# Attention pipeline: half of the value products in front of the next block's last pair of projections, the value projection behind them

**Profile.** The page is one execution under the profiler, slowest core; times in us unless marked ns, Lnnn a source line. Parts: engine busy times, 40 slices in busy tenths (PEclk is TensorE's granted clock), DMA queues, the critical chain, the costliest instruction groups (busy, mean ns, idle before and its releaser), DMA issues.

```text
span 790.0 us, 11654 instructions
## 1 busy us (share of the span) xinstructions
PE 654.9 (83%) x4451; PEld 622.9 (79%) x4451; DVE 489.4 (62%) x1009; ACT 328.0 (42%) x709; POOL 291.9 (37%) x337
## 2 busy tenths in 40 slices
PE   4998956999999869499898989799997433899995
PEld 4998836999999859388887888798887433899994
DVE  5667654566748568177877683918635651577773
ACT  4454422535435342647451515052232200767661
POOL 0124451537355553031526260602501362044444
PEclk9999976999999979699999999999998855999998
DMA  8354319800000002000100000000300036345632
GB/s 284 102 154 131 110 23 300 158 1 1 1 1 1 1 1 75 6 1 1 55 1 1 2 1 1 1 1 0 134 0 1 1 120 228 145 156 171 240 104 64
DMA packets 30520, 54.92 MB, mean 70 GB/s; under 512 B 5538, under 2 KB 22690, under 8 KB 29186
## 3 DMA queue, kind: packets, MB, share of 16 engines
q1 hardware_dynamic: 28082, 46.71, 19.2%
q0 software_dynamic: 2384, 7.49, 2.6%
HBM read 38.42 MB, written 15.77 MB: 69 GB/s over the span
## 4 chain that ended last, share of the span: by engine, by line
PE 52%; DVE 20%; issue 14%; POOL 7%; DMA 4%; ACT 3%; SPq 1%; POOLq 0%; ACTq 0%; DVEq 0%
PE ps L1361 9%; PE ps L1362 9%; PE ps L1363 9%; PE ps L1521 8%; PE ps L1551 7%; DVE t_rope L880 5%; PE ps L1505 5%; DVE work_a L759 1%; POOL out L686 1%; DVE s_att L896 1%; DVE soft_small L904 1%; DVE xn_rows L810 1%; DVE soft_small L899 1%; POOL wff_lo L566 1%; DMA w_even<-in_wexp 1%
## 5 line engine op out<-in xcount | busy, mean ns | idle before, releaser
L596 POOL TENSOR_TENSOR a_lo<-work_b,a_hi 128x384 fp32r<-128x384 f32 x64 | 70.9, 1115 | 75.1 <-ACT a_hi L1174 75.0
L1521 PE MATMUL ps<-s_att,v_spread 128*128 128x96 f32 x512 | 64.1, 289 | 19.9 <-issue 10.9
L1521 PEld LDWEIGHTS ps<-s_att,v_spread 128*128 128x128 f32 x512 | 63.1, 205 | 20.7 <-issue 20.7
L1361 PE MATMUL ps<-wtok_hi,xa_hi 128*128 128x256 f32 x192 | 59.6, 310 | 10.0 <-DVE xa_lo L716 8.4
L1505 PEld LDWEIGHTS ps<-q_att,k_spread 128*128 128x128 f32 x512 | 66.7, 203 | 1.5
L1181 ACT ACTIVATE work_b<-ps,vecs 128x384 f32<-128x384 f32 x64 | 37.2, 581 | 69.4 <-DVE work_b L833 27.9
L1505 PE MATMUL ps<-q_att,k_spread 128*128 128x96 f32 x512 | 65.7, 285 | 0.0
L839 DVE TENSOR_TENSOR work_b<-work_b 128x384 f32<-128x384 f32 x60 | 38.0, 634 | 32.6 <-ACT work_b L1181 32.6
L1361 PE MATMUL ps<-wff_hi,a_hi 128*128 128x256 f32 x192 | 54.3, 283 | 2.8 <-POOL a_lo L596 2.8
L1362 PE MATMUL ps<-wtok_lo,xa_hi 128*128 128x256 f32 x192 | 54.8, 285 | 0.0
L1363 PE MATMUL ps<-wtok_hi,xa_lo 128*128 128x256 f32 x192 | 54.8, 285 | 0.0
(11 more groups left out here) (248 smaller groups left out, 1945.9 us busy)
## 6 DMA issues: line engine op xcount, KB each, us to landing
xs<-zero_row SPq DMA_DIRECT2D x2, 3072.0 KB, 24.3
x_raw<-in_x SPq DMA_DIRECT2D x11, 512.0 KB, 3.5
w_even<-in_wexp SPq DMA_DIRECT2D x4, 1024.0 KB, 6.8
w_even<-in_wexp SPq DMA_DIRECT2D x8, 512.0 KB, 5.4
w_odd<-in_wexp SPq DMA_DIRECT2D x4, 1024.0 KB, 6.4
rest_rows<-xs SPq DMA_DIRECT2D x8, 387.0 KB, 3.5
xs_rows<-xs SPq DMA_DIRECT2D x8, 384.0 KB, 4.1
wtok_raw<-in_wtok SPq DMA_DIRECT2D x4, 512.0 KB, 5.5
```

The costliest lines, as they stand in the source:

```text
L596: nc.gpsimd.tensor_tensor(al[:, c % 4, :], accB[:, c % 4, :], ah[:, c % 4, :].bitcast(F32), ALU.subtract).then_inc(FB["lo_ready"], 1)
L1361: mm(dst, w[0], x[0], start=first, stop=False, skip_group_check=mixed)
L1521: ins = mm(ps[:, 4 + 2 * n + hp, b * 96:(b + 1) * 96], vC[:, 4 * q + b, hp * P:(hp + 1) * P], src, start=True, stop=True)
```

**Old kernel.**

| | before |
|---|---|
| median of three runs | 793.74 us (791.64 to 794.18) |
| profiled execution, its own time | 791.79 us |
| its span in the profile | 790.0 us |
| mean granted TensorE clock | 0.922 |
| busy, whole span | PE 83%, DVE 62%, ACT 42%, POOL 37% |
| the attention blocks | about 292 to 623 us of the span |
| busy in 340 to 385 us (45 us) | PE 41.38, DVE 39.70, ACT 20.72, POOL 15.26 us |
| one rope multiply on VectorE (L880) | 537 ns mean, 112 of them; a rope of block 1 took 1.88 us |
| one turn (L909), as the chain of waits has it | 0.63 us |
| eviction of the turned router input (L1295) | 0.82 us |

**Computes.**

```python
def _L1_attn_ref(x, Wqkv, Wproj, bproj):          # 16 heads of 16
    qkv = (x @ Wqkv.T).reshape(B, T, 3, H, hd).transpose(2, 0, 3, 1, 4)
    q, k, v = (qkv[0], qkv[1], qkv[2])
    q = q * cos + _rotate_half(q) * sin
    k = k * cos + _rotate_half(k) * sin
    ...
    attn = jax.nn.softmax(scores, axis=-1)
    y = jnp.einsum('bhqk,bhkd->bhqd', attn, v)
    y = y.transpose(0, 2, 1, 3).reshape(B, T, C)
    return y @ Wproj.T + bproj

def _attention(x, wq, wk, wv, wo):                # 16 query heads of 64, 4 key heads
    q = (x @ wq).reshape(b, t, HQ, K)
    k = (x @ wk).reshape(b, t, HKV, K)
    v = (x @ wv).reshape(b, t, HKV, V)
    ...
    p = jax.nn.softmax(scores, axis=-1)
    out = jnp.einsum('bghtT,bThv->btghv', p, v).reshape(b, t, HQ * V)
    return out @ wo

h = x + _attention(_rmsnorm(x, g1), wq, wk, wv, wo)
return h + _moe(_rmsnorm(h, g2), router_w, router_b, w1, w2, w3)
```

**Change tried.** TensorE's list in `body`: all pairs of projections but the last stay in front; then the first half of the value products, the last pair, the second half of the value products, the value projection, and the router's turn. The list for VectorE and GpSimd changes only where the next block has two pairs: "rope 1" goes behind "turn 0" and "turn 1". ScalarE's list is as it was.

```diff
@@ -171,8 +171,10 @@
 
     first = [("rope", 0), ("sum", 0), ("weigh", 0), ("sum", 1), ("weigh", 1), ("rope", 1)]
     second = [("sum", 2), ("weigh", 2), ("sum", 3), ("weigh", 3)]
-    if pairs <= 2:
-        return [s for s in first if s[0] != "rope" or s[1] < pairs] + [("turn", 0), ("turn", 1)] + second + [("turn", 2), ("turn", 3)]
+    if pairs == 0:
+        return [s for s in first if s[0] != "rope"] + [("turn", 0), ("turn", 1)] + second + [("turn", 2), ("turn", 3)]
+    if pairs == 2:
+        return first[:-1] + [("turn", 0), ("turn", 1), ("rope", 1)] + second + [("turn", 2), ("turn", 3)]
     return first + second + [("rope", 2), ("turn", 0), ("turn", 1), ("rope", 3), ("turn", 2), ("turn", 3), ("rope", 4)]
 
 
@@ -1526,18 +1528,19 @@
                 scores(i, nxt)
                 if i == NBLK - 1:
                     pe.wait_ge(w2_lo_ready, 1)
-                if nxt:
-                    for p in range(pairs(i + 1)):
-                        project(i + 1, p)
-                    values(i + 1)
+                for p in range(pairs(i + 1) - 1):
+                    project(i + 1, p)
                 output(i, 0)
                 if nxt:
-                    pe.wait_ge(AT["t_ready"], turns(i + 2))
+                    project(i + 1, pairs(i + 1) - 1)
                 else:
                     pe.wait_ge(AT["h_ready"], i)
+                output(i, 1)
+                if nxt:
+                    values(i + 1)
+                    pe.wait_ge(AT["t_ready"], turns(i + 2))
                 if i > NBLK:
                     moe_turn(i - NBLK - 1)
-                output(i, 1)
                 if i > NBLK:
                     moe_logits(i - NBLK - 1)
                 pe.wait_ge(AT["y_ready"], 4 * i + 4)
```

**Predicted.** TensorE was taken as the busiest engine in eight successive attention blocks. Blocks 1 and 2 +24, block 0 +2, blocks 3 and 4 -5, blocks 5 to 7 +3 gave +24 us: 818 us, 8 in 10 between 808 and 828.

**Outcome.** The kernel now needs 4.0% more time.

The changed kernel took 824.32 us (median of four runs, 824.17 to 824.42), against 792.97 us of the kernel before in the same comparison: a ratio of 1.0396, 95% interval 1.0376 to 1.0415. The profiled span went from 790.0 to 822.4 us. In the changed kernel a line has a number two higher than before, up to TensorE's `body`, and three higher from that function's output projection on; the kernels of the experiments have numbers of their own.

What follows compares the result with a forecast made beforehand.

Steps and rivals of the forecast that it cites:

- The first half of the value products cannot start earlier than before, and only one pair is left to fill the gap: 6.6 us idle.: Block 1: pair 0 ends at 349.1, the first half starts no earlier than about 355.7; 6.6 us idle replaces 0.84 and 0.82.
- Rope 1 waits for the last pair, and the weighings of the second half stand behind it on GpSimd: 5.5 us.: Second gap, blocks 1 and 2: rope work precedes sums and weighings 2 and 3; second half starts 5.5 us after pair 1.
- The idle time slows the next half: 2 to 3.5 us per block.: Blocks 1 and 2: 2 to 3.5 us added, since 6.54 us idle was earlier followed by a half taking 5.89, not 3.7.
- Block 0 waits for ScalarE anyway, so it costs 2 us.: Block 0 already waits until 326.57; only the moved value projection shows, less the 1.1 us it hides: +2 us.
- Blocks 3 and 4 win 5 us.: Eviction and two rope waits go, a transpose wait comes (-1 each); a later 1.83 us wait and slow stretch go: -5 together.
- Blocks 5 to 7 lose 3 us to the exposed eviction of the router's input.: Router's input turned behind the last products exposes its 0.8 us eviction and handoffs: about 1.2, 1.2 and 0.7 us, +3.
- If the weights of blocks 0 to 2 were early enough, it would end near 788 us; the queue order speaks against it.: Strongest opposing case, blocks 0 to 2: both halves start unhindered, only hidden waits count, near 788 us; any faster outcome given 0.02.

**Why the prediction was right in sign and mechanism, and short on the clock.**

Measured 824.32 us, forecast 818 with a range of 808 to 828. The steps of the prediction stand in italics below, in short. The main cause is that in each of blocks 1 and 2 TensorE was left without work in two gaps, one ahead of each half of the value products (32 matmuls each); the two blocks together grew by 29.4 us. About 18.6 us of it are the new order (9.3 per block, what remains when the gaps are filled with throw-away matmuls) and 10.8 us the clock that fell in the gaps (what that filler gave back).

- *The first half of the value products cannot start earlier than before, and only one pair is left to fill the gap: 6.6 us idle.* Right. The wait was 6.57 us and the half of block 1 began at 355.26, 17.3 us into its block, where it had begun at 356.15, 17.6 us into it. Putting the value projection back in front of it shortened block 1 from 45.36 to 40.78 us.
- *Rope 1 waits for the last pair, and the weighings of the second half stand behind it on GpSimd: 5.5 us.* Right. The wait was 5.69 us in blocks 1 and 2. With rope 1 moved behind all four transposes of the weights (the turns) in both queues, and nothing else, it vanished and the whole kernel took 805.32 us instead of 824.32. This one queue place was more than half of the loss.
- *The idle time slows the next half: 2 to 3.5 us per block.* This is the step that failed, by its size. The prediction took it from one gap before (6.54 us idle, then a half of 5.89 us) and charged little more than that for two. The two halves took 6.96 and 6.43 us in block 1 and 6.50 and 6.19 in block 2, against 3.7: 6.0 and 5.3 us per block. Keeping TensorE busy through the gaps gave back 5.75 and 5.03. Blocks 1 and 2 were forecast at +24 and cost +29.4. The profile of block 1 shows the granted clock at 1.00 before the gap and at 0.51, the lower of its two levels (1.2 of 2.4 GHz), over the whole first half. The Trainium skill, page "TensorE: Matmul & The Clock Gate", section "HAM oscillation — how this bites in real kernels", describes this for a kernel whose waits are long enough to throttle the clock: every burst of matmuls behind such a wait starts cold, so the cost returns each time. By that rule both gaps of a block are paid; the trace agrees, with 3.3 and 2.7 us in block 1.
- *Block 0 waits for ScalarE anyway, so it costs 2 us.* It ended 0.6 us earlier, and what the step missed is when ScalarE gets to it. ScalarE must first copy weights that a transfer brings, and only then evicts what the second half waits for. In all six traces that half began 7.77 to 7.85 us after the copy; the copy itself began at 318.76 us before and at 316.02 in the changed kernel. In block 0 of both, ScalarE's copy and TensorE's second half:

```profile
318.76 2.76 ACT L1263 ACTIVATE w2q_hi<-w2q_raw 128x3072 fp32r<-128x3072 f32 x1 [12.46 <-DMA wr<-in_wr]
326.57 6.65 PE L1521 MATMUL ps<-s_att,v_spread 128*128 128x96 f32 x32 [10.88 <-issue]
```

```profile
316.02 2.77 ACT L1265 ACTIVATE w2q_hi<-w2q_raw 128x3072 fp32r<-128x3072 f32 x1 [10.78 <-DMA wr<-in_wr]
323.79 7.15 PE L1523 MATMUL ps<-s_att,v_spread 128*128 128x96 f32 x32 [5.79 <-ACT y_att L1226]
```

  From the second half's start to the end of the block it took 14.2 us where it had taken 12.0: the 2 us of the prediction are there (half a microsecond of them is a slower second half), and a copy that began 2.7 us earlier hid them. The copy began between 316.00 and 318.84 us in the six traces; what moves it was not tested.
- *Blocks 3 and 4 win 5 us.* They won 3.3. The waits went as forecast (the wait for x_rows fell from 1.83 to 0.65 us), but block 3's first half took 5.41 us, at a granted clock of 0.72 from its start at 449 us to 455. With rope 1 moved behind all four turns it took 3.78 us, and block 3 37.79 us instead of 39.44.
- *Blocks 5 to 7 lose 3 us to the exposed eviction of the router's input.* They lost 6.5. The exposed waits are there, 0.90 us in each of the three. The rest is mostly the output projection: in block 6 it took 12.15 us where it had taken 10.46, and its first third in block 7 took 5.41 us where it had taken 3.72. The clock around the start of block 6's output projection (572.77 us before, 600.11 after), first before, then after:

```profile
572.00:576.00 4.00, 4.00 (x21) 3.60 (x22) 0.18 (x1) 3.88 (x11) 0.00 (x0) 1.00 0.00 0
```

```profile
599.00:603.00 4.00, 4.00 (x18) 3.39 (x18) 0.18 (x1) 3.88 (x12) 0.00 (x0) 0.73 1.02 420
```

With the old order in blocks 3 to 7 and the new one in 0 to 2, blocks 5 to 7 took 47.89, 47.90 and 38.03 us, 8.5 us less than in the changed kernel; in all four kernels with the new order there, blocks 5 and 6 took 50.39 us or more. So the slow stretch comes with the order, but not only with it: block 5 before had one, too, without the exposed wait. The DMA traffic of the second row (420 GB/s) is not what does it: block 5 of the changed kernel had a granted clock of 0.62 from 550 to 554 us with no traffic. What lowers the clock stays open: the wait ahead of the logits was not taken away by itself.

- *If the weights of blocks 0 to 2 were early enough, it would end near 788 us; the queue order speaks against it.* The weights were not early. Even with rope 1 out of the way the first gap stayed (6.58 us) and the kernel took 805.32 us.

The misses add up: +5.4 in blocks 1 and 2, -2.6 in block 0, +1.7 in blocks 3 and 4, +3.5 in blocks 5 to 7, 8.0 us in all, which is the 32.0 us by which the end of block 7 moved, less the 24 forecast for the sum.

**What to carry to other kernels.**

When work moves from in front of a wait to behind it, look at what else was filling that wait: the projections and the value projection were not in the way of the value products, they hid the time the weights took. Then follow the moved producer into every in-order queue that consumes it: one rope placed ahead of two weighings, and now fed later, cost 17 us in two blocks, and moving that one entry got it back. Charge each new idle gap of TensorE of the size seen here (4 to 7 us) twice, once for the gap and once for the slow matmuls behind it, and do so for each of them; the gaps under 1 us that the filler left cost nothing more than themselves.

**What the runs showed of the hardware that was not expected.**

Behind a gap of 6.57 us the whole following burst of 32 matmuls ran at a granted clock of 0.51, 6.96 us against 3.78 with the gap filled. Behind a gap of 4.07 us it was almost the same (6.54 us), while gaps of 0.71 and 0.88 us had no such effect. Behind the 1.54 us gap ahead of block 3's first half it went both ways: 5.41 us in the changed kernel and with the filler, 3.78 us with rope 1 moved. Throw-away matmuls in a gap made the kernel faster than leaving TensorE idle, by 10.1 us of 824.3, though they computed nothing that was used. A value projection that follows a 2.93 us wait took 4.35 us for 3.1 us of work, and the value products behind it then ran at full clock: there the slow stretch was paid once, by what came first.
